# Score masks added by VectorE, and a query stack laid out by group

**Profiler page.** How to read it: one execution, slowest core, us unless ns; L and a number is a source line. 1 busy time by engine, 2 the same in 40 slices (tenths; PEclk the granted TensorE clock), 3 DMA queues, 4 the chain that set the end, 5 groups by cost and what they waited for, 6 DMA issues and landing times.

```text
span 831.9 us, 30514 instructions; the slowest of 8 cores (819.6 to 831.9 us)
## 1 busy us (share of the span) xinstructions
PE 731.2 (88%) x10528; PEld 457.1 (55%) x10528; DVE 583.0 (70%) x975; ACT 567.1 (68%) x1149; POOL 371.2 (45%) x333
## 2 busy tenths in 40 slices
PE   4779898888998998989989999899989987899974
PEld 3424333345565665756656666666656665566652
DVE  4657667507987887778878877668777785567732
ACT  3304565787788787887878868688687785568723
POOL 9503123253575544555436445364453544334430
PEclk9657999999999999999999999899999998799986
DMA  3237100017565464655546546365454754335410
GB/s 101 67 65 193 56 2 2 13 30 219 173 189 153 135 186 136 189 155 132 173 130 189 156 124 171 104 188 158 130 154 113 211 138 124 93 83 168 132 34 14
DMA packets 90653, 103.64 MB, mean 125 GB/s; under 512 B 10884, under 2 KB 80516, under 8 KB 90244
## 3 DMA queue, kind: packets, MB, share of 16 engines
q1 hardware_dynamic: 90504, 101.69, 43.9%
HBM read 24.06 MB, written 1.55 MB: 31 GB/s over the span
## 4 chain that ended last, share of the span: by engine, by line
PE 68%; issue 7%; DVE 7%; ACT 6%; DMA 5%; POOL 4%; SPq 3%; DVEq 0%; ACTq 0%; POOLq 0%
PE pqk L1265 10%; PE pattn L1344 7%; PE pscore L1316 7%; PE py L1355 7%; PE pqk L1295 6%; PE a_pacc L529 4%; DMA rinv<-rinvc 4%; PE pattn L1329 3%; PE a_pG L474 3%; PE a_pS L494 3%; PE pqk L1363 2%; PE px L1363 2%; PE px L1400 2%; DVE a_halfmax L379 2%; PE px L1379 2%
## 5 line engine op out<-in xcount | busy, mean ns | idle before, releaser
L886 POOL TENSOR_TENSOR prob<-prob,rec 128x320 f32<-128x320 f32 (+2 forms) x96 | 103.2, 1074 | 296.5 <-DVE rec L1003 296.5
L882 POOL TENSOR_TENSOR rot<-rot,swp 128x640 f32<-128x640 f32 (+5 forms) x96 | 145.8, 1519 | 17.6 <-DVE swp L967 17.6
L967 DVE TENSOR_TENSOR rot<-raw,table 128x640 f32<-128x640 f32 (+5 forms) x96 | 104.4, 1087 | 26.1 <-ACT raw L1141 26.1
L442 ACT ACTIVATE a_work<-a_pS 128x544 f32<-128x544 f32 x118 | 67.6, 624 | 66.7 <-PE a_pS L494 66.6
L978 DVE SCALAR_TENSOR_TENSOR qkn<-rinv,rot 128x640 f32<-128x640 f32 (+5 forms) x96 | 86.3, 899 | 31.2 <-DMA rinv<-rinvc 28.5
L1149 ACT ACTIVATE lnss<-pqk,epsc 128x320 f32<-128x320 f32 (+5 forms) x96 | 50.1, 522 | 82.1 <-PE pqk L1295 81.3
L985 DVE TENSOR_REDUCE negm<-pscore 128x5 f32<-128x320 f32 (+2 forms) x96 | 46.0, 479 | 66.6 <-PE pscore L1316 65.8
L1265 PE MATMUL pqk<-x_high,wqk_high 128*128 128x320 f32 (+5 forms) x192 | 78.7, 410 | 14.7 <-DVE x_low L919 11.8
L379 DVE TENSOR_REDUCE a_halfmax<-a_pG 128x1 f32<-128x512 f32 x102 | 68.3, 690 | 27.1 <-PE a_pG L474 26.5
L967 DVE TENSOR_TENSOR swp<-swp,table 128x640 f32<-128x640 f32 (+5 forms) x96 | 79.0, 823 | 8.0 <-DMA swp<-raw 7.5
L1355 PE MATMUL py<-ot,wo 128*128 128x320 f32 (+4 forms) x192 | 78.6, 493 | 1.6 <-ACT ot L1175 1.6
(11 more groups left out here) (159 smaller groups left out, 1607.4 us busy)
## 6 DMA issues: line engine op xcount, KB each, us to landing
swp<-raw SPq DMA_DIRECT2D x112, 160.0 KB, 2.3
rinv<-rinvc SPq DMA_DIRECT2D x112, 160.0 KB, 2.9
vb<-va SPq DMA_DIRECT2D x52, 192.0 KB, 2.9
raw_w<-in_w_qk SPq DMA_DIRECT2D x48, 128.0 KB, 2.5
vb<-va SPq DMA_DIRECT2D x32, 128.0 KB, 2.4
raw_w<-in_w_v SPq DMA_DIRECT2D x24, 128.0 KB, 2.4
wo<-in_w_oB SPq DMA_DIRECT2D x24, 128.0 KB, 2.9
swp<-raw SPq DMA_DIRECT2D x16, 192.0 KB, 2.9
```

What stands on the lines that cost most here:

```text
L442: nc.scalar.activation(prob[:, n % NPROB, :].rearrange("p (c n) -> p c n", c=C), chunks(score_tile(n)), ACT.Exp, scale=SCALE_A).then_inc(e ...
L882: nc.gpsimd.tensor_tensor(rot[:, u % 2, :, 0:n], rot[:, u % 2, :, 0:n], swp[:, u % 2, :, 0:n], ALU.add).then_inc(rotated, 1)
L886: nc.gpsimd.tensor_tensor(prob_view(u), prob_view(u), by_column(rec, u), ALU.mult).then_inc(prob_ready, 1)
L967: nc.vector.tensor_tensor(dst[:, u % 2, :, 0:n], src[:, u % 2, :, 0:n], table[:, which:4:2, lo:hi], ALU.mult).then_inc(done, 1)
```

**Starting point.**

- median of 3 runs: 829.54 us (826.83 to 839.14)
- profiled execution: 833.43 us, span of the slowest core 831.9 us
- busy PE / PEld: 731.2 us (88%) / 457.1 us (55%)
- busy DVE / ACT / POOL: 583.0 us (70%) / 567.1 us (68%) / 371.2 us (45%)
- chain that ended last, by engine: PE 68%, issue 7%, DVE 7%, ACT 6%, DMA 5%, POOL 4%, SPq 3%
- L1308, mask product on PE: 96 times, median 309 ns
- L1316, score products on PE: 3,584 times, 73.9 us busy
- L985, column maxima on DVE: 96 times, mean 479 ns
- L992, scores less maxima on DVE: 96 times, median 490 ns
- DVE idle until L1316 had written the scores: 65.8 us, 67 times
- PE idle before L1308 until DVE had written qkn: 13.6 us, 10 times

**Computes.**

```python
# local attention, one layer
mask = (it < jb) | (it > jb + w) | (jb == -1)
sim = jnp.einsum('bhwie,bhwje->bhwij', bq, bk2) * QK_SCALE
sim = jnp.where(mask, -jnp.finfo(sim.dtype).max, sim)
attn = jax.nn.softmax(sim, -1)
out = jnp.einsum('bhwij,bhwje->bhwie', attn, bv2)
...
# first attention
scores = jnp.einsum('bqhd,bkhd->bhqk', q, k) / math.sqrt(d)
coefs = jax.nn.softmax(scores, axis=-1)
coefs = jnp.where(causal[None, None], coefs, 0.0)
out = jnp.einsum('bhqk,bkhd->bqhd', coefs, v).reshape(B, S, H)
```

**Change tried.** In the layers the product of an identity and the mask, which opened the accumulation in the score bank, is gone. The score products write the bank with `start=True`, and VectorE adds the mask (bf16, in SBUF) to the scores into `prob`; the maxima are then taken from `prob` and subtracted there. The next unit's scores wait for that addition (`score_taken`) instead of for the subtraction. The bank is cleared once, since odd numbers of blocks leave a lane unwritten.

In the first attention the query stack is ordered by group, then head, so that the four heads of a group are 4 x 544 = 2,176 contiguous columns, 17 tiles of 128. A tile of maxima may now take in the end of one head and the start of the next (`tile_pieces`), and the 17 rows of shifts of a group are sent as one transfer instead of five. The first group's tiles are taken in the order `FIRST_ORDER`.

```diff
-MAXIMA = GROUP * FULL + 1
+MAXIMA = GROUP * W // P
+FIRST_ORDER = (0, 5, 9, 13, 1, 6, 10, 14, 2, 7, 11, 15, 3, 8, 12, 16, 4)
...
+def tile_pieces(t):
+    pieces, row = [], 0
+    while row < P:
+        i, q = divmod(t * P + row, W)
+        rows = next(n for n in (P, P // 2, P // 4) if row % n == 0 and row + n <= P and q + n <= W)
+        pieces.append((i, q, row, rows))
+        row += rows
+    return pieces
...
             for g in range(NG):
                 sp.wait_ge(m_ready, g + 1)
-                for i in range(GROUP):
-                    sp.dma_start(shift[:, g, i, 0:FULL * P], negmt[FULL * i:FULL * (i + 1), :]).then_inc(m_in, 16)
-                sp.dma_start(shift[:, g, :, FULL * P:W], negmt[GROUP * FULL:MAXIMA, :]).then_inc(m_in, 16)
+                sp.dma_start(qs[SHIFT_ROW:SHIFT_ROW + 1, g * GROUP * W:(g + 1) * GROUP * W], negmt[:, :]).then_inc(m_in, 16)
...
-                    for hd in range(GROUP) if t == MAXIMA - 1 else (t // FULL,):
+                    for hd, q, row, n_rows in tile_pieces(t):
+                        at = (g * GROUP + hd) * W + q
...
-                        last = nc.tensor.matmul(gbank(n)[rows, :], qs[0:SHIFT_ROW, h * W + q0:h * W + q0 + rows.stop - rows.start],
+                        last = nc.tensor.matmul(gbank(n)[row:row + n_rows, :], qs[0:SHIFT_ROW, at:at + n_rows],
...
+            dve.wait_ge(mask_ready, 1)
+            dve.wait_ge(*first_over)
+            nc.vector.memset(pscore[:, :], 0.0).then_inc(score_cleared, 1)
...
+            def take_score(u):
+
+                f = chunk(u)
+                first_own = (ORIGIN - queries(f)[0]) // QB
+                strip, begin = (first_own % 2, SPECIAL - first_own // 2) if f % C == 0 else (0, SPECIAL + 1)
                 dve.wait_ge(scored, u + 1)
-                nc.vector.tensor_reduce(negm[:, u % 2, some], score_view(u), axis=AX.X, op=ALU.max, negate=True).then_inc(max_ready, 1)
-
-            def below_maximum(u):
-
-                dve.wait_ge(max_ready, u + 1)
                 if u >= 2:
                     dve.wait_ge(turned, u - 1)
-                nc.vector.tensor_tensor(prob_view(u), score_view(u), by_column(negm, u), ALU.add).then_inc(below_ready, 1)
+                nc.vector.tensor_tensor(prob_view(u), score_view(u), mask[:, strip, begin:begin + COLUMNS[f], :], ALU.add).then_inc(score_taken, 1)
+
+            def column_maxima(u):
+
+                some = slice(0, COLUMNS[chunk(u)])
+                dve.wait_ge(score_taken, u + 1)
+                nc.vector.tensor_reduce(negm[:, u % 2, some], prob_view(u), axis=AX.X, op=ALU.max, negate=True).then_inc(max_ready, 1)
+
+            def below_maximum(u):
+
+                dve.wait_ge(max_ready, u + 1)
+                nc.vector.tensor_tensor(prob_view(u), prob_view(u), by_column(negm, u), ALU.add).then_inc(below_ready, 1)
...
                 pe.wait_ge(qk_ready, u + 1)
-                pe.wait_ge(dve_init, 1)
                 if u:
-                    pe.wait_ge(below_ready, u)
-                nc.tensor.matmul(pscore[:, 0:columns * KB], identb[:, :], mask[:, strip, begin:begin + columns, :].rearrange("p b n -> p (b n)"),
-                                 start=True, stop=False, skip_group_check=True)
+                    pe.wait_ge(score_taken, u)
+                else:
+                    pe.wait_ge(score_cleared, 1)
...
-                                                qkn[rows, k_slot(u), at - WIN:at + QB], start=False, stop=True, skip_group_check=True)
+                                                qkn[rows, k_slot(u), at - WIN:at + QB], start=True, stop=True, skip_group_check=True)
```

More of the change, by code:

```diff
@@ L224, in first_attention @@
         NDMA_STACK = 16 * 2 * len(TERMS_Q)
-        NDMA_SHIFT = 16 * (GROUP + 1)
+        NDMA_SHIFT = 16
         GUARD = MAXIMA * KC
@@ L274, in part_to_stacks @@
                             src = part_scr[side, part, :, 0:n].rearrange("(h r) n -> r h n", r=DA)
-                            sp.dma_start(rows[:, heads, :], src[:, heads, :]).then_inc(stacks_in[which], 16)
+                            place = slice(which * GROUP, (which + 1) * GROUP) if side == 0 else heads
+                            sp.dma_start(rows[:, place, :], src[:, heads, :]).then_inc(stacks_in[which], 16)
             group_heads = lambda g: slice(g, HA, NG)
@@ L286, in sync @@
                 part_to_stacks(part, 1, group_heads(1))
-            shift = qs[SHIFT_ROW:SHIFT_ROW + 1, :].rearrange("a (i g n) -> a g i n", g=NG, n=W)
             for g in range(NG):
                 sp.wait_ge(m_ready, g + 1)
-                for i in range(GROUP):
-                    sp.dma_start(shift[:, g, i, 0:FULL * P], negmt[FULL * i:FULL * (i + 1), :]).then_inc(m_in, 16)
-                sp.dma_start(shift[:, g, :, FULL * P:W], negmt[GROUP * FULL:MAXIMA, :]).then_inc(m_in, 16)
+                sp.dma_start(qs[SHIFT_ROW:SHIFT_ROW + 1, g * GROUP * W:(g + 1) * GROUP * W], negmt[:, :]).then_inc(m_in, 16)
                 if g == 0:
@@ L368, in vector @@
                 dve.wait_ge(first_filled, t + 1)
-                at = t if t == MAXIMA - 1 else t % GROUP * FULL + t // GROUP
+                at = FIRST_ORDER[t]
                 ins = nc.vector.tensor_reduce(negm[:, at:at + 1], first_tile(t)[:, :], axis=AX.X, op=ALU.max, negate=True)
@@ L470, in g_step @@
                     t, c = i // KC, i % KC
-                    for hd in range(GROUP) if t == MAXIMA - 1 else (t // FULL,):
+                    for hd, q, row, n_rows in tile_pieces(t):
+                        at = (g * GROUP + hd) * W + q
                         h = head(g, hd)
-                        rows, q0 = (slice(hd * OWN, (hd + 1) * OWN), FULL * P) if t == MAXIMA - 1 else (slice(0, P), t % FULL * P)
-                        last = nc.tensor.matmul(gbank(n)[rows, :], qs[0:SHIFT_ROW, h * W + q0:h * W + q0 + rows.stop - rows.start],
+                        last = nc.tensor.matmul(gbank(n)[row:row + n_rows, :], qs[0:SHIFT_ROW, at:at + n_rows],
                                                 ks[0:SHIFT_ROW, h * S + c * BANK:h * S + (c + 1) * BANK], start=True, stop=True,
@@ L491, in score @@
                 h = head(g, hd)
+                at = (g * GROUP + hd) * W
                 dst = score_tile(n)
@@ L494, in score @@
                     last = nc.tensor.matmul(dst[:, c * BANK:c * BANK + CHA], ks[:, h * S + kt * P:h * S + (kt + 1) * P],
-                                            qs[:, h * W + c * CHA:h * W + (c + 1) * CHA], start=True, stop=True)
+                                            qs[:, at + c * CHA:at + (c + 1) * CHA], start=True, stop=True)
                 last.then_inc(scored, 1)
@@ L539, in first_maxima @@
                     pe.wait_ge(first_used, t - GROUP + 1)
-                for i in range(GROUP) if t == MAXIMA - 1 else (t % GROUP,):
+                for i, q, row, n_rows in tile_pieces(FIRST_ORDER[t]):
                     of_head = slice(i * LANE, i * LANE + DA)
-                    rows, q0 = (slice(i * OWN, (i + 1) * OWN), FULL * P) if t == MAXIMA - 1 else (slice(0, P), t // GROUP * P)
-                    last = nc.tensor.matmul(first_tile(t)[rows, c * BANK:(c + 1) * BANK], rest[of_head, 0, q0:q0 + rows.stop - rows.start],
+                    last = nc.tensor.matmul(first_tile(t)[row:row + n_rows, c * BANK:(c + 1) * BANK], rest[of_head, 0, q:q + n_rows],
                                             rest[of_head, 1, c * BANK:(c + 1) * BANK], start=True, stop=True, skip_group_check=True)
@@ L599, in prologue_buffers @@
     sb = lambda n, s, d=F32: ctx.enter_context(nc.sbuf_tensor(n, s, d))
-    mask, identb, epsc = sb("mask", [P, 2, STRIP, KB], BF16), sb("identb", [P, P], BF16), sb("epsc", [P, 3])
+    mask, epsc = sb("mask", [P, 2, STRIP, KB], BF16), sb("epsc", [P, 3])
     wqk = [sb(f"wqk_{n}", [P, NP, 2 * P], F32R) for n in ("high", "low")]
@@ L607, in prologue_buffers @@
     xa, xb = sb("xa", [P, 2, SLOTS + 1]), sb("xb", [P, SLOTS + 1])
-    return mask, identb, epsc, wqk, wv, xs, xa, xb
+    return mask, epsc, wqk, wv, xs, xa, xb
 def layers(nc, sem, first, prologue, early_free, first_over, w_qk, w_v, w_o, w_1, w_2, xnt, oa, den_scr, inv_scr, out):
-    mask, identb, epsc, wqk, wv, xs, xa, xb = prologue
+    mask, epsc, wqk, wv, xs, xa, xb = prologue
     with ExitStack() as ctx:
@@ L652, in layers @@
         w_high, w_split, x_high, x_split = sem("w_high"), sem("w_split"), sem("x_high"), sem("x_split")
-        layer_eps_set, pool_init, dve_init = sem("layer_eps_set"), sem("pool_init"), sem("dve_init")
+        layer_eps_set, pool_init, mask_ready, score_cleared = (sem(n) for n in ("layer_eps_set", "pool_init", "mask_ready", "score_cleared"))
         projected, raw_ready, squared = sem("projected"), sem("raw_ready"), sem("squared")
@@ L658, in layers @@
         cos_done, sin_done, rotated, qk_ready = sem("cos_done"), sem("sin_done"), sem("rotated"), sem("qk_ready")
```

(36 more changed lines are left out.)

**After the run.** Slower: a run takes 5.1% more time than it did.

With the change the kernel took 872.29 us (865.81 to 881.94, 4 runs) against 834.34 us of the kernel before on the same chip (4 runs): a ratio of 1.0506, 95% interval 1.0375 to 1.0638. It is slower by 5%. The ratio is of the executions without those in a slower state, so the two medians alone divide to a little less.

A forecast was written before the change was run, and what follows sets the result against it. TensorE was taken to set the pace in the layers. The terms summed as 829.5 - 24 + 10 - 3 = 812.5 us, raised to 814 us, 8 times in 10 between 802 and 829.

The forecast's parts named there:

- The maxima's matmuls stay as many within one or two: First attention: the count of TensorE products for the maxima was to stay nearly unchanged, with no time charged for it.
- The mask product gives 24 us: Layers: dropping one 128x128 product from each of 96 units frees TensorE about 0.25 us a unit, 24 us in all.
- took 1.5 us off for it: Sum of 812.5 us raised to 814 us, for the part of the 24 us that waits for other engines anyway.
- VectorE's extra pass gives 10 us back: Layers: of 46 us of added VectorE work, about 0.4 us reaches TensorE in each of about 25 feed-forward slots.
- the bank comes free two passes earlier: Layers: the score bank, free two VectorE passes sooner, was to help a little; no size given.
- The single transfer of shifts saves 3 us: First attention: one transfer of a group's shifts for five removes about 2.5 us of issues, once or twice: 3 us.
- The strongest way to the other side: Layers: VectorE paces most slots, half its 46 us shows against 24 saved, time 832 us; slower by over 2% had chance 0.08.

**Why the prediction was wrong.**

The prediction was 814 us, 2% faster; the kernel became 5% slower. The main causes of the measured time are two, of about equal weight, and each was run by itself: the first attention's part alone took 849.99 us (ratio 1.0239), the layers' part alone 848.69 us (ratio 1.0241). Their sum, 4.8%, agrees with the 5.06% of the whole within its interval. In the first attention the cause is that tiles cut at a head's end change the width of TensorE's products and so end their overlap (15 us); in the layers it is that the subtraction of the maxima now reads both its sources from SBUF and waits there for GpSimd (12.5 us).

- **"The maxima's matmuls stay as many within one or two" (first attention).** The count came out near (44 products a group against 40) and the conclusion failed; this is the largest miss. A tile that runs over the end of a head became two or three products of 32 and 64 columns. At the granted clock of 0.50 in this stage they cost 15 us: with each mixed tile of the first group made one product of 128 columns, which leaves out the maxima of the other head's queries in it, the kernel took 834.89 us instead of 849.99 us. A narrow piece takes as long as a full one (1.06 us), and each change of width ends the overlap, between tiles and inside a cut one. Pieces of one width that fill different columns start within 0.02 us of each other, even two of the same head. From the first cut tile on TensorE worked in twelve stretches of one width, 1.9 us each; with only the order changed, so that a full tile stood no longer between two cut ones, there were seven, and the stage ended 6.3 us earlier. The Trainium skill has what ends the overlap in "TensorEngine Tiling (Array Packing)", section Key Properties: "Changing tiling mode (not just tile) drains the TensorE". The trace agrees, with 2.07 us for the two instructions of a full tile between mixed ones where full tiles among themselves start 0.28 us apart. A count of products is no price; what overlaps them is.

- **The mask product gives 24 us.** It gives 6 us: with the product and the masks gone and nothing added to VectorE, the layers took 595.1 us against 600.8 us. The 0.21 us from its start to the next product were read as its cost. In a unit of 256 columns the distance from the last projection product to the first score fell only from 0.35 to 0.22 us, and over all units and cores its median fell from 0.39 to 0.24 us. That is 0.15 us a unit, 14 us over 96 units, and less than half of it reached the end of the layers; where the rest went was not followed. The prediction took 1.5 us off for it. The 5.7 us are themselves no closer than 3 us, by which layers of the same instructions differed from kernel to kernel.

- **VectorE's extra pass gives 10 us back.** This term held, for what it counted. The pass itself was sized right (45.9 us busy against 46 forecast). With the added pass and the masked scores kept in PSUM the layers took 603.7 us, 8.6 us more than with neither product nor pass, by the ratios 12 us (1.0073 against 0.9927), against the 10 us forecast. That the bank comes free two passes earlier was misread: the addition is now ahead of that point, so it is one pass.

- **Left out: where the operands lie.** The diff also moves the source of the subtraction from PSUM to SBUF. That pass then took 765 ns in the mean, and 73.4 us in all where it takes 45.7 us from PSUM. With the masked scores kept in PSUM the layers' part took 836.18 us instead of 848.69 us: 12.5 us, over two thirds of what the layers' part lost. The pass waits for GpSimd rather than being slower by itself. On 320 columns it took 476 to 494 ns in each of the 220 cases, over the eight cores, in which no GpSimd instruction ran beside it. In all 255 cases in which it took over 600 ns one was under way at its start, and it ended 0.35 us after GpSimd's work did. With its scores in PSUM it never took over 494 ns, with GpSimd busy at its start in 275 of 512 cases. The Trainium skill names this in "SBUF — State Buffer", section Who interferes with whom: a VectorE instruction with two SBUF inputs contends with a GpSimd instruction that reads SBUF. The trace agrees, with a mean of 813 ns from SBUF against 487 ns from PSUM on 320 columns.

- **The single transfer of shifts saves 3 us.** Locally it does. In the first group the time from the first issue to the first scores went from 4.36 us (54.74 to 59.10) to 2.10 us (68.79 to 70.89). But the narrow pieces came back in the maxima of the other three groups. TensorE's groups there from 50 to 212 us, by shape, before and after (busy us, mean ns | idle before):

```profile
L474 PE MATMUL a_pG<-a_kstack,a_qstack 96*128 96x512 bf16 x96 | 38.8, 416 | 9.2 <-DVE a_halfmax L379 7.7 <-DMA a_kstack<-part_scr 1.3
L474 PE MATMUL a_pG<-a_kstack,a_qstack 96*32 96x512 bf16 x24 | 2.4, 386 | 0.0
```

```profile
L485 PE MATMUL a_pG<-a_kstack,a_qstack 96*128 96x512 bf16 x84 | 33.7, 410 | 5.2 <-DVE a_halfmax L390 4.9
L485 PE MATMUL a_pG<-a_kstack,a_qstack 96*64 96x512 bf16 x24 | 7.7, 419 | 0.8 <-DVE a_halfmax L390 0.8
L485 PE MATMUL a_pG<-a_kstack,a_qstack 96*32 96x512 bf16 x24 | 5.1, 423 | 0.4 <-DVE a_halfmax L390 0.4
```

  They add 5.3 us of busy time off and on the path (46.5 against 41.2 us). With the single products in the first group alone, the group's scores started about 2 us earlier than before, and the first score of the layers still came at 195.2 us against 194.0 us before. So the 3 us were spent again; that it was on these pieces is argued from their busy time, and no run takes them out.

- **The strongest way to the other side** was that VectorE paces most slots, with 832 us. Its own terms give less: half of 46 us, less 24 and 3 us, is 825.5 us. Its direction held for the layers, whose part alone took 848.69 us; it knew neither the longer subtraction nor the pieces, and so its 832 us lay 40 us short.

Put together from the two instants, the layers by the kernel with their part alone: the first group's pieces 13.9 us (209.1 against 195.2 us), the rest of the first attention 1.2 us; in the layers 5.7 us gained by the product, 8.6 us lost by the pass, 13.2 us by the sources in SBUF (616.9 against 603.7 us). In the whole change the layers lost 12.8 us, 3 us less than these three give. What stays open is the granted clock: it was 0.899 to 0.935 over the cores in the kernel after and 0.924 to 0.945 with the layers' part alone, against 0.941 to 0.953 before, and no run tells how much of the layers' loss went through it.

**What to carry to other kernels.**

Before a layout is made contiguous, look at what the tile borders then cut through: a border inside a tile turns one wide product into several narrow ones, and where the other products overlap each other that costs far more than the transfers it saves. If narrow products can't be avoided, keep those of one width together, whatever their heads. When work moves to another engine, price its every pass by where its operands will lie afterwards; where GpSimd is busy, leaving one operand of a VectorE pass in PSUM was worth 12.5 us here. Price the product that goes by what starts when without it, not by its own length.

**What the runs showed of the hardware.**

- One TensorE instruction of an fp32 product of 8 rows and 512 columns took 1.06 us at a granted clock of 0.50 whether its weights were 32, 64 or 128 columns wide, and two of 64 columns took 1.06 us together. Two of the same head and width, into different halves of the columns, also started within 0.01 us of each other.
- A VectorE subtraction with both sources in SBUF that started while a GpSimd instruction was under way ended 0.35 us after that one in all 255 cases over 600 ns; with one source in PSUM none of 275 took over 494 ns.
- Before the first 64x32 weight load after a 128x128 product the weight loads stood idle for 0.16 us; with a 128x128 bf16 product between them the two distances, 0.14 and 0.21 us, added to 0.35 us instead of 0.22 us.
- VectorE adding a mask in PSUM in place, bf16 from SBUF, took 497 ns on 320 columns, 8 ns more than writing the sum to SBUF (489 ns).
